# Second causal attention of a six-block network: the heads of a group placed on two halves of TensorE's rows, and the last two feed-forward stages written out without a loop

## What was changed

Three things. (1) Where the head width is 8 (b1) a group's heads alternate between partitions 0 to 63 and 64 to 127 of Q; K is there twice. A score product addresses 48 rows (51 with the maxima) of its half, and the order of `scores1` is changed so that two heads of different halves alternate chunk by chunk. The mask of the diagonal is added by two products of 64 rows instead of one of 128. A group's loads become 24 DMAs instead of 13, its maxima 6 instead of 3. (2) For all heads, `scores1` no longer includes the rows of the maxima, so Q needs no zero rows; the K buffers are set to one as a whole. (3) f0 and f1 are written out on all engines, with two output banks in PSUM (`py`) instead of one, and f1 stores each chunk of 512 tokens when its last addition is done. Branches of the new code for two pieces (`two`, `low`) and for f32r are not used by either head width.

```diff
+@dataclass(frozen=True)
+class Split:
+    dt: object
+    pieces: int
+    pairs: tuple
+    halves: int
+    def rows(self, dh, half=0, maxima=0):
+        return slice(half * (P // 2), half * (P // 2) + len(self.pairs) * dh + maxima)
+    def half(self, h):
+        return h % self.halves
+    def slot(self, h):
+        return h // self.halves
+    def keys(self, kh):
+        return max(1, kh // self.halves)
...
+SPLITS = {16: Split(BF16, 3, ((0, 0), (0, 1), (1, 0), (0, 2), (2, 0), (1, 1)), 1), 8: Split(BF16, 3, ((0, 0), (0, 1), (1, 0), (0, 2), (2, 0), (1, 1)), 2)}
...
 def quad_rows(Q, K, q_scr, k_scr, i, dh):
-    mrow = len(PAIRS) * dh
-    for n, (a, b) in enumerate(PAIRS):
-        rows = slice(n * dh, (n + 1) * dh)
-        yield Q[rows, :, :], q_scr[a, i:i + 1].rearrange("o h p n -> p (o h) n")
-        yield K[rows, :, :], k_scr[b, i:i + 1].rearrange("o h p n -> p (o h) n")
-    yield Q[mrow:mrow + PIECES3, :, :], Q[ROWS:ROWS + PIECES3, :, :]
+    split = SPLITS[dh]
+    hv = split.halves
+    for half in range(hv):
+        for n, (a, b) in enumerate(split.pairs):
+            rows = slice(half * (P // 2) + n * dh, half * (P // 2) + (n + 1) * dh)
+            for t, scr, part in ((Q, q_scr, a), (K, k_scr, b)):
+                mine = scr[part, i:i + 1]
+                if mine.shape[1] > 1:
+                    mine = mine.rearrange("o (s v) p n -> v p (o s) n", v=hv)[half]
+                else:
+                    mine = mine.rearrange("o h p n -> p (o h) n")
+                yield split.words(t[rows, :, :]), mine
...
 def attention(...):
-    chunks = [(h, qt, kc) for h in range(4) for qt in range(ST) for kc in range(2)
-              if not causal or kc * CH < (qt + 1) * P]
+    split = SPLITS[dh]
+    hv = split.halves
+    chunks = [(h, qt, kc) for first_head in range(0, 4, hv) for qt in range(ST) for kc in range(2)
+              for h in reversed(range(first_head, first_head + hv)) if not causal or kc * CH < (qt + 1) * P]
...
                 def scores1(q, n):
-                    cols = width(n)
-                    pe.matmul(s1[:, bank1(q, n), 0:cols], Q[u][0:ROWS, h, qt * P:(qt + 1) * P],
-                              K[u][0:ROWS, h % kh, kc * CH:kc * CH + cols], start=True, stop=True).then_inc(s1_full, 1)
+                    cols, rows, slot = max(least, width(n)), split.rows(dh, split.half(h)), split.slot(h)
+                    pe.matmul(s1[:, bank1(q, n), 0:cols], Q[u][rows, slot, qt * P:(qt + 1) * P],
+                              K[u][rows, slot % split.keys(kh), kc * CH:kc * CH + cols],
+                              start=True, stop=True).then_inc(s1_full, 1)
...
                 def scores2(q, n, h):
-                    ins = pe.matmul(s2[:, bank, q0:CH], K[u][0:ROWS, h % kh, kt * P:(kt + 1) * P],
-                                    Q[u][0:ROWS, h, c * CH + q0:(c + 1) * CH], start=True, stop=not diagonal(n))
+                    half, slot = split.half(h), split.slot(h)
+                    rows, from_ = split.rows(dh, half, split.pieces), min(q0, CH - least)
+                    ins = pe.matmul(s2[:, bank, from_:CH], K[u][rows, slot % split.keys(kh), kt * P:(kt + 1) * P],
+                                    Q[u][rows, slot, c * CH + from_:(c + 1) * CH], start=True, stop=not diagonal(n))
                     if diagonal(n):
-                        ins = pe.matmul(s2[:, bank, q0:q0 + P], ident_bf[:, :], mask_kq[:, :], start=False, stop=True)
+                        H = P // hv
+                        mine = slice(half * H, (half + 1) * H)
+                        for j in range(hv):
+                            cols = (j + 1) * H
+                            ins = pe.matmul(s2[:, bank, q0:q0 + cols], ident_bf[mine, j, :], mask_kq[mine, j, 0:cols],
+                                            start=False, stop=j == hv - 1)
                     ins.then_inc(s2_full, 1)
...
-def gated_ffn(nc, name, X, xn, ident, experts, rest):
+def gated_ffn(nc, name, X, xn, experts, out=None):
-        py = ph.psum("py", [P, TPC, D])
+        py = [ph.psum(f"py{u}", [P, TPC, D]) for u in range(2)]
...
             def _(sp):
                 experts.load(sp, ahead, E)
+                if out is not None:
+                    rows = out.rearrange("b (n p) d -> p (b n) d", p=P)
+                    for c in range(NCH):
+                        sp.wait_ge(y_out, (c + 1) * E)
+                        ts = slice(c * TPC, (c + 1) * TPC)
+                        sp.dma_start(rows[:, ts, :], X[:, ts, :]).then_inc(stored, 16)
+                    sp.wait_ge(stored, 16 * NCH)
...
-                with pe.Fori(0, NCH // 2) as j:
-                    for k in range(2 * E):
-                        hidden(j, k)
-                        if k >= 2:
-                            down(j, k - 2)
-                    down(j, 2 * E - 2)
-                    down(j, 2 * E - 1)
+                for n in range(N):
+                    hidden(n)
+                    if n >= 2:
+                        down(n - 2)
+                down(N - 2)
+                down(N - 1)
...
-        store(nc, X, out)
```

More of the change, by code:

```diff
@@ L12 @@
 from contextlib import ExitStack
+from dataclasses import dataclass
 import concourse.bass as bass
@@ L33 @@
 ST = S // P
-ROWS, PIECES3 = 99, 3
 NEG = -1e30
@@ L441, in qkv @@
     N = nm * NCH
+    split = SPLITS[dh]
+    two = split.pieces == 2
     with Phase(nc, name) as ph:
@@ L445, in qkv @@
         qf = ph.sb("qf", [P, N, CH])
-        pieces = [ph.sb(f"q{n}", [P, 2 * nm, CH], BF16) for n in range(PIECES3)]
+        pieces = [ph.sb(f"q{n}", [P, 2 * nm, CH], split.dt) for n in range(split.pieces)]
         pq = ph.psum("pq", [P, 2, CH])
@@ L530, in _ @@
                         if n == nm - 1:
-                            set_constant_rows(pool, first, first_set)
+                            set_constant_rows(pool, first[1], split, first_set)
                 else:
-                    set_constant_rows(pool, first, first_set)
+                    set_constant_rows(pool, first[1], split, first_set)
             @block.tensor
@@ L540, in project @@
                     if n >= 2:
-                        pe.wait_ge(biased, n - 1)
+                        pe.wait_ge(cut if two and not rms else biased, n - 1)
                     three_terms(pe, pq[:, n % 2, :],
@@ L619, in casts @@
                         act.activation(pieces[0][:, slot(n), :], qf[:, n, :], ACT.Copy).then_inc(cast1, 1)
-                        second(n)
+                        if not two:
+                            second(n)
                     for n in range(2 * nm):
@@ L633, in _ @@
                         free(act, n)
[L634 to L638, removed]
+                        if two:
+                            moved(n, pieces[0][:, slot(n), :]).then_inc(cast1, 1)
+                        else:
+                            moved(n, qf[:, n, :])
+                            moved(n, pieces[0][:, slot(n), :]).then_inc(biased, 1)
+                            if n:
+                                second(n - 1)
+                    if not two:
+                        second(N - 1)
             @block.vector
@@ L656, in rest, with low @@
                     dve.tensor_tensor(qf[:, n, :], qf[:, n, :], pieces[0][:, slot(n), :], ALU.subtract).then_inc(rest1, 1)
+                def low(n):
+                    dve.wait_ge(cast1, n + 1)
+                    free(dve, n)
+                    hi, lo = f(pieces[0][:, slot(n), :]), pieces[1][:, slot(n), :]
+                    if rms:
+                        dve.tensor_tensor(lo, qf[:, n, :], hi, ALU.subtract).then_inc(cut, 1)
+                    elif q_bias is not None:
+                        dve.scalar_tensor_tensor(out=lo, in0=pq[:, n % 2, :], scalar=bias[:, n % nm:n % nm + 1], in1=hi,
+                                                 op0=ALU.add, op1=ALU.subtract).then_inc(cut, 1)
+                    else:
+                        dve.tensor_tensor(lo, pq[:, n % 2, :], hi, ALU.subtract).then_inc(cut, 1)
                 def third(n):
@@ L679, in _ @@
                         head(n)
-                    if n and rms:
+                    if n and rms and not two:
                         third(n - 1)
+                    if two and not rms:
+                        low(n)
                     if rms and n >= (NCH - 2) * nm:
@@ L685, in _ @@
                         done = 2 * (n + 1 - (NCH - 2) * nm)
[L686 to L689, removed]
+                    if two and rms:
+                        low(n)
+                    if not two:
+                        rest(n)
+                        if n and not rms:
+                            third(n - 1)
+                if not two:
+                    third(N - 1)
                 for t in range(done, NT):
@@ L787, in attention @@
     with Phase(nc, name) as ph:
-        Q = [first[0]] + [ph.sb(f"Q{u}", [P, 4, S], BF16) for u in range(1, R)]
-        K = [first[1]] + [ph.sb(f"K{u}", [P, kh, S], BF16) for u in range(1, R)]
```

(155 more changed lines are left out.)

153 lines of the change are left out of this document (38 added, 115 removed).

## The program it belongs to

```python
x = L0_attn_a_x
x = x + _L0_attn_a_ref(_layernorm(x), ...)      # a0: 16 heads of 16, not causal
x = x + _L0_ffn_ref(_layernorm(x), ...)         # m0
x = x + _L0_attn_b_ref(_layernorm(x), ...)      # b0
x = x + _L0_ffn_ref(_layernorm(x), ...)         # m1
x = x + _L1_attn_a_ref(_layernorm(x), ...)      # a1: 16 heads of 16, causal
x = x + _L1_ffn_ref(_layernorm(x), ...)         # f0
x = x + _L1_attn_b_ref(_layernorm(x), ...)      # b1
x = x + _L1_ffn_ref(_layernorm(x), ...)         # f1

def _L1_attn_b_ref(x, Wq, Wk, Wv, Wo):          # HQ, HKV = 32, 8: 4 heads share one K and V
    hd = D // HQ                                # 8
    q = (x @ Wq).reshape(B, S, HKV, G, hd)
    k = (x @ Wk).reshape(B, S, HKV, hd)
    v = (x @ Wv).reshape(B, S, HKV, hd)
    scores = jnp.einsum('bskgd,btkd->bkgst', q, k) * scale
    scores = jnp.where(causal, scores, -inf)
    probs = jax.nn.softmax(scores, axis=-1)
    return jnp.einsum('bkgst,btkd->bskgd', probs, v).reshape(B, S, D) @ Wo

def _L1_ffn_ref(x, W1, W2, W3):
    hidden = fwht(jax.nn.silu(x @ W1.T) * (x @ W3.T))   # 1024 wide
    return hidden @ W2.T
```

## Baseline

| | before |
|---|---|
| time, median of 3 (lowest, highest) | 2520.34 us (2518.81, 2522.78) |
| the profiled execution: time, span | 2521.32 us, 2519.6 us |
| mean granted TensorE clock in it | 0.913 of full speed |
| busy: TensorE, VectorE, ScalarE, GpSimd | 86%, 67%, 53%, 15% |
| b1's exponentials, first to last start | 1821.0 to 2319.9 us |

### Its profile

The page is one execution under the profiler, slowest core; times in us unless marked ns, Lnnn a source line. Parts: engine busy times, 40 slices in busy tenths (PEclk is TensorE's granted clock), DMA queues, the critical chain, the costliest instruction groups (busy, mean ns, idle before and its releaser), DMA issues. The chain is left out here.

```text
span 2519.6 us, 40505 instructions
## 1 busy us (share of the span) xinstructions
PE 2163.4 (86%) x13236; PEld 1255.7 (50%) x13236; DVE 1684.8 (67%) x4564; ACT 1329.8 (53%) x2768; POOL 371.4 (15%) x416
## 2 busy tenths in 40 slices
PE   3779999988983897993789997997899999999797
PEld 2422333327882776892533334786433333333686
DVE  4489999927555544655588874556788888883655
ACT  2626777775552333562536675334276676676332
POOL 2340101003323100423120003201100000000400
PEclk7758999998995998996879998998699999999899
DMA  2255534215441002552544420101211000000100
GB/s 86 67 104 157 78 56 96 48 71 202 144 138 49 1 0 103 192 152 79 128 52 53 53 28 22 32 0 33 66 19 18 17 18 17 18 15 1 51 1 33
DMA packets 114583, 157.36 MB, mean 62 GB/s; under 512 B 25672, under 2 KB 87624, under 8 KB 113000
## 3 DMA queue, kind: packets, MB, share of 16 engines
q1 hardware_dynamic: 108248, 138.18, 22.6%
q0 software_dynamic: 6144, 16.79, 2.1%
HBM read 101.86 MB, written 57.49 MB: 63 GB/s over the span
## 5 line engine op out<-in xcount | busy, mean ns | idle before, releaser
L1092 ACT ACTIVATE a_at_PR<-a_at_s 128x512 f32<-128x512 f32 (+3 forms) x896 | 439.0, 555 | 209.7 <-PE a_at_s L1004 159.1
L1117 DVE TENSOR_REDUCE a_at_mxp<-a_at_s 128x1 f32<-128x512 f32 x640 | 405.0, 683 | 42.5 <-PE a_at_s L989 40.9
L1092 ACT ACTIVATE b_at_PR<-b_at_s 128x512 f32<-128x512 f32 (+3 forms) x768 | 342.9, 490 | 145.1 <-PE b_at_s L1008 99.6
L1114 DVE CUSTOM_DVE_ANT_0 b_at_junk<-b_at_s,b_at_mask 128x128 bf16<-128x128 f32 (+3 forms) x512 | 237.9, 486 | 51.8 <-PE b_at_s L989 36.0
L1023 PE MATMUL a_at_o<-a_at_PR,a_at_VS 128*32 128x512 f32 (+3 forms) x1792 | 218.2, 559 | 0.1
L989 PE MATMUL a_at_s<-a_at_K,a_at_Q 99*128 99x512 bf16 (+1 forms) x560 | 203.8, 374 | 6.2 <-DVE a_at_mxp L1114 3.5
L1117 DVE TENSOR_REDUCE b_at_mxp<-b_at_s 128x1 f32<-128x512 f32 x256 | 175.8, 687 | 29.1 <-PE b_at_s L989 28.0
L1004 PE MATMUL a_at_s<-a_at_Q,a_at_K 99*128 99x512 bf16 (+3 forms) x560 | 189.0, 357 | 5.3 <-ACT a_at_PR L1092 5.1
L1023 PE MATMUL b_at_o<-b_at_PR,b_at_VS 128*32 128x512 f32 (+3 forms) x1536 | 163.6, 498 | 0.1
L989 PE MATMUL b_at_s<-b_at_K,b_at_Q 99*128 99x512 bf16 (+1 forms) x480 | 153.1, 339 | 9.8 <-DVE b_at_mxp L1114 6.2
L989 PE MATMUL a_at_s<-a_K,a_Q 99*128 99x512 bf16 (+1 forms) x336 | 137.1, 427 | 17.2 <-PEq L64 11.3
(11 more groups left out here) (355 smaller groups left out, 4982.9 us busy)
## 6 DMA issues: line engine op xcount, KB each, us to landing
m_xb<-xs SPq DMA_DIRECT2D x92, 128.0 KB
ys<-m_ysb SPq DMA_DIRECT2D x92, 128.0 KB, 1.7
cuts<-a_at_w_cut SPq DMA_DIRECT2D x9, 1232.0 KB, 5.4
m_whi<-cuts SPq DMA_DIRECT2D x18, 616.0 KB, 14.5
m_wlo<-cuts SPq DMA_DIRECT2D x18, 616.0 KB, 15.5
a_at_Q<-q SPq DMA_DIRECT2D x60, 128.0 KB
a_at_K<-k SPq DMA_DIRECT2D x60, 128.0 KB
q<-a_p_q SPq DMA_DIRECT2D x48, 128.0 KB, 1.8
```

The costliest lines, as they stand in the source:

```text
L1092: act.activation(PR[:, n % 4, h, q0:CH], s2[:, bank2(q, n, h), q0:CH], ACT.Exp, scale=scale).then_inc(p_ready, 1)
L1114: dve.tensor_tensor_reduce(junk[:, bank, 0:cols], s1[:, bank, 0:cols], mask[:, CH - cols:CH], 1.0, NEG, ALU.add, ALU.max, to).then_inc(s1_ ...
L1117: dve.tensor_reduce(to, s1[:, bank, 0:cols], AX.X, ALU.max).then_inc(s1_free, 1)
```

## Measured

The edit cost 1.4% of the run time.

The changed kernel takes 2558.02 us (median; 2540.64 to 2570.55), the kernel before 2521.56 us in the same comparison: a ratio of 1.0139, 95% interval 1.0074 to 1.0204. It is slower by about 36 us, where 68 us less had been forecast. The profiled execution spans 2550.8 us, 31.2 us more than before. The four executions of the changed kernel differ by 30 us, those of the kernel before by 7, and the longer one took, the lower was its mean granted clock: 2540.64 us at 0.895, 2552.57 at 0.891, 2563.46 at 0.887, 2570.55 at 0.884.

A forecast was written before the change was run, and what follows sets the result against it. TensorE was taken to bound b1 before and VectorE after the change; 51 us from b1, 8 from f0 and f1 and about 9 from the store make 68 us less, 2452 us, range 2420 to 2492.

The forecast's parts named there:

- TensorE sets the pace of b1 before: In b1 before the change, TensorE is busy for 48.6 of 50 us at the full granted clock and sets the pace.
- The two halves run side by side: In b1, score products of two row halves overlap; all paired, a group's 31 us falls by some 8.
- VectorE then sets the pace, at 27.8 us: In b1 after the change, VectorE bounds a group at 27.8 us, 3.4 us less, 51 us over 15 groups.
- The clock stays at full: In b1, the full granted clock noted before the change was silently assumed afterwards too; no size given.
- The feed-forward and the store, 17 us: In f0 and f1, 8 us saved at loop ends and output-bank waits; about 9 us from store under f1's products.
- The named way to a slower time: In b1, halves not running side by side add 2 to 3 us to each of 16 groups, about 2545 us; slower 0.06.

## Afterwards

### Why the prediction was wrong

The main cause of the measured outcome: the score products of b1 address 48 or 51 rows instead of 99, and with them TensorE's granted clock falls to half (1.2 GHz) again and again. Before, it stayed at 2.4 GHz in all but the first of the stage's groups. The last 14 groups now take 34.20 us on average where those at full clock take 31.45 us: 2.75 us a group, 38 us in all. Letting each product address all 64 rows of its half, the further ones zero in Q, with the order, the columns and the masks as they were, took the time at half clock from 7.0 to 1.4 us a group and the kernel from 2558.0 to 2515.3 us.

The rows are not all that the clock hangs on. With 48 or 51 rows as in the changed kernel, but VectorE reading half of the columns so that a group takes 29.2 us on average, the time at half clock was 1.5 us a group (2467.2 us in one run). With every first score product issued twice it was 3.0 us.

Point by point:

- **TensorE sets the pace of b1 before: right.** It was busy for 31.05 of a group's 31.90 us, at a clock of 1.00.
- **The two halves run side by side: right, but the term was too large.** Products of different halves start 10 ns apart. The prediction let TensorE's work fall by about 8 us a group, less 1 us for the second mask; at full clock its busy time fell from 31.05 to 27.57 us, by 3.5. The 8 us were for every score product paired; in the trace, 22 of a group's 96 start within 50 ns of the one ahead. The Trainium skill states (TensorEngine Tiling (Array Packing), Key Properties) that different tiles can load weights and multiply in parallel; for the multiplications the trace agrees, with those 10 ns.
- **VectorE then sets the pace, at 27.8 us: the first step that failed.** It was worked out from VectorE's busy time of 26.1 us, as if VectorE could be kept full. At full clock a group takes 31.45 us and VectorE is still busy for only 26.2 of them. TensorE issues its products in a fixed order and has three banks for the first scores, those from which VectorE takes the maxima; its waits for VectorE to release one grew from 0.5 to 3.7 us a group, while VectorE waits 5.7 us for TensorE. So 3.2 of the 3.5 us that TensorE gained went into such waits. With VectorE reading half of the columns, TensorE's waits fell to 1.2 us and a group at full clock to 28.5 us. The Trainium skill warns of it (TensorEngine Tiling (Array Packing), PSUM Bottleneck: tiling speeds up TensorE but not the evacuation of PSUM); this case agrees, with 3.7 us of waits. So even at the full clock the gain would have been 0.45 us a group, some 7 us instead of 51.
- **The clock stays at full: the second step that failed, and the one that turned a small gain into a loss.** The prediction noted the full granted clock of the stage before and carried it over unsaid. After, the clock fell in 12 of the last 14 groups; before it fell in none of them.
- **The feed-forward and the store, 17 us: right.** With that part alone the kernel took 2506.6 us, 16.6 us less than before. By the profiled executions the stretch behind b1 gave 11.5 us of it, where 13 had been put on f1 and the store. The last of the four stores is issued 3.8 us ahead of the end; the others lie under f1.
- **The named way to a slower time came out near, for another reason.** It put 2545 us on halves that don't run side by side and on switches of shape. They do run side by side; the loss is the clock's, for which the prediction had no term, so that the closeness is luck.

By the profiled executions the sum closes: 1.6 us up to b1's first exponential, plus 40.0 us over b1, less 10.4 us behind it, are the 31.2 us of the difference. Of the 40 us, 38.5 are the clock's in the last 14 groups (14 times 2.75), the first group, at a clock of 0.59 instead of 0.80, adds 4.3 us, and what the halves save at full clock takes off 4.6 us (14 times 31.78 less 31.45; the last group before is shorter than the others). The last group is shorter with the halves too, 29.96 us at full clock in the run with 64 rows; counted so, the clock's part and the saving are both 1.5 us larger. The 1.8 us that are left lie outside these groups.

TensorE's waiting alone does not explain the fall. In the changed kernel it waits for VectorE for 3.7 us in a group at a clock of 1.00 and for 3.8 us in one at 0.83, and with 64 rows it still waits for 3.7 us. With the first products put back into their old order it waited for 1.2 to 1.7 us and spent more time at half clock (11.4 us a group, 2575.8 us in one run). With all heads on one half of the rows, so that nothing runs side by side, it was busy without a pause and stayed at half clock for whole groups of 61.18 us (2946.7 us). That waiting has no part in it is not shown: the run in which VectorE read half of the columns cut the waits to 1.2 us and the time at half clock with them.

What stays open: what in TensorE's load the clock follows, besides the rows (how many products run side by side and how closely they follow each other changed with it in these runs); why 64 rows a half still leave 1.4 us a group at half clock; and how much in the run on one half comes from the masks of 128 rows between products of 51. And the halves, with the clock mostly back, still don't pay: 2515.3 us against 2506.6 us with the feed-forward part alone.

### What to carry to other kernels

Where a change shortens the contraction of the products that pace a stage, look at the granted clock of the changed stage by group, and separate the groups at 1.00 from the others: that tells the loss by the clock from the loss by waits at once. Rows that hold zeros in one operand and ones in the other were no idle ballast in this kernel: with 16 or 13 of them more in each score product, the time at half clock fell from 7.0 to 1.4 us a group. And time freed on an engine counts only as far as the banks between it and its consumer let it run ahead; take a consumer's floor from a run that feeds it, not from its busy time.

### What was not expected of the hardware

A TensorE that is busy all the time can stay at half clock: with products of 48 and 51 rows, one at a time, its clock was 0.50 over whole groups with 61.18 of 61.18 us busy, where the same columns with 99 rows (48 or 51 of them zero in Q) ran at 1.00; the masks of 128 rows are in both. In the order with two halves, 13 or 16 more rows in each product, zero in Q, took most of the time at half clock away. And two row halves whose products overlap with starts 10 ns apart saved only 3.5 of 31.05 us of TensorE's busy time in a group, with 22 of 96 score products starting so close behind another one.
